# Ten of sixteen key and value units in three fp32r products, with new places for the splits and fills

**Trace summary.** One profiled execution on the slowest core, in us unless ns is written; L12 is line 12 of the kernel. 1 busy time (PEld: TensorE's weight loads), 2 busy tenths in 40 slices (PEclk: granted clock), 3 DMA queues, 4 the chain that ended last, 5 costly groups with the idle time before them and its releaser, 6 DMA issues.

```text
span 183.7 us, 3754 instructions; the slowest of 8 cores (181.1 to 183.7 us)
## 1 busy us (share of the span) xinstructions
PE 173.6 (95%) x1242; PEld 151.8 (83%) x1242; DVE 97.0 (53%) x303; ACT 96.6 (53%) x258; POOL 39.3 (21%) x58
## 2 busy tenths in 40 slices
PE   7899897999999999999999999999988999999894
PEld 7877685888787887987989999988977999988792
DVE  2349940243997225974695557633496454560400
ACT  3157984243689553533365465673345555676250
POOL 4203110061321003784050503501251000000300
PEclk9999999999999999999999999999999999999999
DMA  4899699887998306995000568849300069100000
GB/s 119 249 355 242 197 343 314 306 248 247 265 336 296 129 4 114 284 274 192 0 0 0 116 200 269 274 124 223 123 0 0 0 131 347 41 0 4 0 0 29
DMA packets 16194, 29.36 MB, mean 160 GB/s; under 512 B 1456, under 2 KB 7344, under 8 KB 16176
## 3 DMA queue, kind: packets, MB, share of 16 engines
q1 hardware_dynamic: 15888, 28.97, 52.3%
q10 hardware_dynamic: 288, 0.16, 0.3%
HBM read 29.00 MB, written 0.13 MB: 159 GB/s over the span
## 4 chain that ended last, share of the span: by engine, by line
PE 88%; DVE 4%; issue 3%; ACT 2%; POOL 1%; DVEq 0%; ACTq 0%; POOLq 0%
PE bank L892 13%; PE bank L889 13%; PE quad L1088 8%; PE quad L1101 8%; PE bank L1135 7%; PE bank L1123 7%; PE quad L1110 4%; PE quad L1065 4%; PE bank L1002 4%; PE bank L959 4%; PE bank L1073 4%; PE quad L944 2%; PE bank L974 2%; PE bank L920 2%; PE bank L908 1%
## 5 line engine op out<-in xcount | busy, mean ns | idle before, releaser
L456 ACT ACTIVATE keys<-bank,vec 128x256 f32<-128x256 f32 x32 | 15.2, 474 | 22.7 <-PE bank L889 22.4
L775 DVE TENSOR_REDUCE nm<-quad 128x1 f32<-128x257 f32 x32 | 13.6, 424 | 21.3 <-PE quad L1101 21.0
L564 ACT ACTIVATE pt<-quad 128x256 f32<-128x256 f32 x32 | 12.3, 383 | 20.7 <-PE quad L1110 20.7
L642 DVE TENSOR_TENSOR vals<-bank,v_bias 128x256 f32<-128x256 f32 x32 | 13.3, 416 | 17.1 <-PE bank L892 15.6
L364 POOL TENSOR_TENSOR kv_l<-raw_kv,kv_h 128x512 fp32r<-128x512 f32 x12 | 15.8, 1327 | 29.9 <-DVE kv_h L650 29.9
L892 PE MATMUL bank<-raw_kv,encT 128*128 128x256 f32 x80 | 21.3, 389 | 0.4 <-DVE vals L642 0.4
L889 PE MATMUL bank<-encT,raw_kv 128*128 128x256 f32 x80 | 20.9, 384 | 0.0
L1088 PE MATMUL quad<-hT,raw_q 128*128 128x128 f32 x128 | 19.7, 277 | 0.0
L1135 PE MATMUL bank<-raw_o,c 128*128 128x256 f32 x64 | 19.3, 384 | 0.0
L570 ACT ACTIVATE pr<-quad,nm 128x257 f32<-128x257 f32 x32 | 15.1, 472 | 7.6 <-DVE nm L775 7.6
L1101 PE MATMUL quad<-keys,qT 128*128 128x257 f32 x64 | 19.1, 379 | 0.0
(11 more groups left out here) (108 smaller groups left out, 341.4 us busy)
## 6 DMA issues: line engine op xcount, KB each, us to landing
raw_kv<-in_kv SPq DMA_DIRECT2D x16, 512.0 KB, 10.8
raw_vb<-in_vb SPq DMA_DIRECT2D x16, 256.0 KB, 9.4
raw_q<-in_q SPq DMA_DIRECT2D x16, 256.0 KB, 5.1
raw_o<-in_o SPq DMA_DIRECT2D x16, 256.0 KB, 4.8
w_up<-in_w SPq DMA_DIRECT2D x1, 1024.0 KB, 14.1
w_down<-in_w SPq DMA_DIRECT2D x1, 1024.0 KB, 19.2
w_up<-in_wf SPq DMA_DIRECT2D x4, 256.0 KB, 5.5
w_down<-in_wf SPq DMA_DIRECT2D x4, 256.0 KB, 6.3
```

The source lines that it names most:

```text
L456: act.activation(unit_keys(u)[:, r, 0:S], fill_bank(p)[:, 0:S], ACT.Identity, bias=col("bk", 2 * u + r), scale=1.0).then_inc(f_key, 1)
```

**Timings so far.**

| | before |
|---|---|
| median of 3 runs | 185.43 us (184.07 to 186.48) |
| profiled execution, its own time | 185.47 us |
| its span on the slowest core | 183.7 us (181.1 to 183.7 over the cores) |
| TensorE busy | 173.6 us, 95% of the span |
| VectorE busy | 97.0 us, 53% |
| ScalarE busy | 96.6 us, 53% |
| GpSimd busy | 39.3 us, 21% |
| granted TensorE clock | 1.0 on all cores |

**Reference program.**

```python
# x: (4, 256, 256); enc: (4, 256, 256); all float32
# layer 0: self-attention (16 heads of 16), cross-attention (16 heads of 16), MLP (1024, gelu tanh)
# layer 1: two wide cross-attentions (16 heads of 128), MLP (1024, gelu)
def _cross_attention(q_in, kv_in, wq, bq, wk, bk, wv, bv, wo, bo, bias_k, bias_v):
    qh = (q_in @ wq + bq).reshape(b, q_len, H, K)
    kh = (kv_in @ wk + bk).reshape(b, t, H, K)
    vh = (kv_in @ wv + bv).reshape(b, t, H, K)
    kh = jnp.concatenate([kh, jnp.broadcast_to(bias_k, (b, 1, H, K))], axis=1)
    vh = jnp.concatenate([vh, jnp.broadcast_to(bias_v, (b, 1, H, K))], axis=1)
    logits = jnp.einsum('bqhk,bthk->bhqt', qh, kh) / scale
    weights = jax.nn.softmax(logits, axis=-1)
    ctx = jnp.einsum('bhqt,bthk->bqhk', weights, vh).reshape(b, q_len, H * K)
    return ctx @ wo + bo
x = x + cross_attention(layer_norm(x), enc, ...)   # twice
```

**Patch.** Units 6 to 15, as twenty halves (keys or values weights of a unit), go in three fp32r products. The low part is written over the raw weights themselves (`kv_l` takes the memory of `raw_kv`); the high parts get a ring of six halves, in the memory of the encoder tokens and of the self-attention weights, which are dead once the self-attention values are projected. The encoder is split at the first cast, which is at the end of self-attention. All lists of places are new, and VectorE's casts and GpSimd's subtractions have lists of their own; of the 64 fills, 39 instead of 40 come before the first wide phase, 13 instead of 16 in it and 12 instead of 8 in the last one. LOW_DVE is empty, so VectorE does none of the subtractions for weights. In GpSimd's part `more()` is called at more places.

```diff
-SPLIT_FROM, RING_W = 10, 2
+RING_H = 6
+
+
+SPLIT = ((6, 0), (6, 1), (7, 0), (7, 1), (8, 0), (8, 1), (9, 0), (9, 1), (10, 0), (10, 1), (11, 0), (11, 1), (12, 0),
+    (12, 1), (13, 0), (13, 1), (14, 0), (14, 1), (15, 0), (15, 1))
+LOW_DVE = ()
 LAG1, TAIL1 = 3, 5
 
...
+    "PE": [[3, 0, 1, 0, 2, 1, 0, 1, 0, 0, 1, 0, 1, 1, 1, 0, 0, 1, 1], [4, 0, 1, 2, 1, 1, 0, 1, 0, 0, 1, 0, 1,
+        2, 2, 0, 4, 0, 2, 0, 3], [1, 0, 0, 0, 1, 0, 1, 0, 0, 2, 0, 0, 0, 0, 1, 0, 1, 1, 0, 0, 0, 1, 4], [1,
+        1, 0, 1, 1, 1, 0, 0, 1, 0, 0, 0, 2, 1, 0, 2, 0, 1, 0, 0, 0, 0, 0]],
+    "ACT": [[1, 1, 0, 0, 0, 0, 1, 0, 0, 0, 0, 1, 0, 0, 1, 0, 1, 0, 1, 0], [1, 1, 0, 0, 1, 0, 1, 0, 0, 0, 0, 1,
+        0, 0, 0, 2, 1, 2, 0, 0, 2], [0, 0, 1, 0, 0, 1, 0, 0, 0, 0, 0, 1, 0, 0, 0, 0, 1, 0, 0, 1, 0, 1, 1],
+        [1, 0, 0, 1, 0, 1, 0, 0, 0, 0, 0, 0, 1, 1, 0, 1, 0, 0, 0, 0, 0, 0, 0]],
+    "DVE": [[0, 0, 0, 0, 1, 0, 0, 1, 0, 0, 0, 0, 2, 1, 0, 0, 1, 0], [1, 0, 1, 0, 1, 0, 0, 0, 1, 0, 0, 0, 1, 2,
+        2, 1, 1, 1, 0], [1, 0, 0, 0, 0, 0, 0, 0, 0, 0, 0, 1, 0, 1, 0, 0, 0, 0, 0, 0, 0, 0, 1, 0, 0, 0, 0, 0,
+        0, 0, 0, 0, 0, 0, 1, 0, 0, 0, 0, 0, 0, 1, 0, 0, 0], [1, 0, 1, 0, 1, 0, 0, 0, 0, 0, 0, 0, 0, 0, 1, 0,
+        0, 0, 0, 0, 0, 1, 0, 0, 0, 0, 0, 0, 0, 1, 0, 0, 1, 0, 0, 0, 0, 0, 0, 0, 0, 0, 0, 0, 0, 1]],
+    "POOL": [[0, 0, 1, 0, 0, 1, 0, 0, 3, 0, 1, 0, 0, 0, 0, 0, 1, 0, 0], [1, 0, 0, 1, 0, 0, 1, 0, 0, 1, 0, 0, 0,
+        0, 1, 0, 0, 0, 0, 0, 0, 0, 0, 0, 0, 0], [0, 0, 0, 0, 0, 1, 0, 0, 0], [1, 0, 0, 1, 0, 0, 0, 1, 0]],
+    "DVE, high": [[0, 0, 0, 0, 0, 0, 0, 0, 0, 0, 0, 0, 0, 0, 0, 0, 0, 1], [1, 0, 0, 0, 0, 0, 0, 0, 0, 0, 0, 0, 1, 1,
+        2, 0, 2, 0, 1], [0, 0, 0, 0, 0, 0, 0, 1, 0, 0, 0, 0, 0, 0, 0, 0, 0, 0, 1, 0, 0, 0, 0, 0, 0, 0, 0, 0,
+        0, 1, 0, 1, 0, 0, 1, 0, 0, 3, 0, 0, 0, 0, 0, 0, 0], [0, 1, 0, 1, 0, 0, 0, 0, 0, 0, 0, 0, 0, 0, 0, 0,
+        0, 0, 0, 0, 0, 0, 0, 1, 0, 0, 0, 0, 0, 0, 0, 0, 0, 0, 0, 0, 0, 0, 0, 0, 0, 0, 0, 0, 0, 0]],
+    "POOL, low": [[0, 0, 0, 0, 0, 0, 0, 0, 0, 0, 1, 0, 0, 1, 0, 0, 1, 0, 0], [0, 0, 0, 1, 0, 0, 1, 1, 1, 0, 0, 0, 1,
+        0, 0, 0, 0, 1, 0, 0, 2, 0, 0, 0, 0, 0], [0, 0, 0, 0, 0, 3, 2, 1, 1], [0, 0, 0, 0, 0, 0, 0, 2, 0]],
+}
+POOL_PLACES = 8
 MLP_PARTS = 4
 RING_KV, RING_VB = 8, 4
 RING_Q, RING_O = 8, 7
-
-SPLITS = {2: (12, 0), 3: (12, 1), 6: (13, 0), 7: (13, 1), 10: (14, 0), 11: (14, 1), 16: (15, 0), 17: (15, 1)}
-
-LOWS = ((0, 0, 0), (0, 0, 2), (0, 0), (3, 0, 1), (0, 0, 0))
 
 
 def build(nc, x_in, enc_in, mask_self, mask_cross, consts, vec_in, row_in, w_qkv_in, w_ao_in, w_q_in, w_kv_in,
...
+        kv_l = sb("kv_l", [P, RING_KV, 4 * D], f32r)
...
+        encTh, encTl = sb("encTh", [P, KD, S], f32r), sb("encTl", [P, KD, S], f32r)
         stack.append(ExitStack())
-        enc_tok = sb("enc_tok", [P, KT, D])
-        w_qkv, w_ao = sb("w_qkv", [P, KD, 3 * D]), sb("w_ao", [P, KD, D])
+        enc_tok, w_qkv = sb("enc_tok", [P, KT, D]), sb("w_qkv", [P, KD, 3 * D])
+        stack.pop().close()
+        kv_h = sb("kv_h", [P, RING_H, 2 * D], f32r)
+
+        stack.append(ExitStack())
+        w_ao = sb("w_ao", [P, KD, D])
...
+        def low_part(i):
+
+            u, c = SPLIT[i]
+            return (t[:, u % RING_KV, weights_of(u, c)] for t in (kv_l, raw_kv))
+
+        def lows_before(i, by_dve):
+            return sum((half in LOW_DVE) == by_dve for half in SPLIT[:i])
 
...
-            low_room, split = (n for part in LOWS for n in part), [SPLIT_FROM]
+            low_room = places("POOL, low")
+            lows = (i for i in range(len(SPLIT)) if SPLIT[i] not in LOW_DVE)
 
             def more():
                 for _ in range(next(low_room)):
-                    for c in range(2):
-                        split_lo(split[0], c)
-                    split[0] += 1
+                    split_lo(next(lows))
                 for _ in range(next(room)):
-                    value_bias(filled[0] + 1)
+                    value_bias(filled[0])
                     filled[0] += 1
 
-            def split_lo(u, c):
-                at = weights_of(u, c)
-                pool.wait_ge(kv_hi, 2 * (u - SPLIT_FROM) + c + 1)
-                pool.tensor_tensor(kv_l[:, u % RING_W, at], raw_kv[:, u % RING_KV, at], kv_h[:, u % RING_W, at],
-                                   ALU.subtract).then_inc(kv_lo, 1)
+            def split_lo(i):
+                pool.wait_ge(kv_hi, i + 1)
+                low, weights = low_part(i)
+                pool.tensor_tensor(low, weights, kv_h[:, i % RING_H, :], ALU.subtract).then_inc(kv_lo, 1)
 
...
+            high_room, high = places("DVE, high"), [0]
 
             def more():
+                for _ in range(next(high_room)):
+                    if high[0] == 0:
+                        encoder_high()
+                        encoder_low()
+                    split_hi(high[0])
+                    split_lo(high[0])
+                    high[0] += 1
...
-            def split_hi(u, c):
-                at = weights_of(u, c)
-                dve.wait_ge(d_kv[u % RING_KV], 16 * (u // RING_KV + 1))
-                if u >= SPLIT_FROM + RING_W:
-                    dve.wait_ge(f_mm, 4 * (u - RING_W) + 4)
-                dve.tensor_copy(kv_h[:, u % RING_W, at], raw_kv[:, u % RING_KV, at]).then_inc(kv_hi, 1)
-
-            def split_encoder():
+            def encoder_high():
+                dve.wait_ge(enc_ev, 1)
                 dve.tensor_copy(encTh[:, :, :], encT[:, :, :]).then_inc(enc_hi, 1)
+
+            def encoder_low():
                 dve.wait_ge(enc_hi, 1)
                 dve.tensor_tensor(encTl[:, :, :], encT[:, :, :], encTh[:, :, :], ALU.subtract).then_inc(enc_lo, 1)
+
+            def split_hi(i):
+                u, c = SPLIT[i]
+                if i < RING_H:
+
+                    dve.wait_ge(enc_ev, 1)
+                    dve.wait_ge(a_vmm, 1)
+                else:
+                    v, b = SPLIT[i - RING_H]
+                    dve.wait_ge(f_mm, 4 * v + 3 + b)
+                dve.wait_ge(d_kv[u % RING_KV], 16 * (u // RING_KV + 1))
+                _, weights = low_part(i)
+                dve.tensor_copy(kv_h[:, i % RING_H, :], weights).then_inc(kv_hi, 1)
+
+            def split_lo(i):
+                if SPLIT[i] in LOW_DVE:
+                    dve.wait_ge(kv_hi, i + 1)
+                    low, weights = low_part(i)
+                    dve.tensor_tensor(low, weights, kv_h[:, i % RING_H, :], ALU.subtract).then_inc(kv_lo2, 1)
 
...
-            for u in range(SPLIT_FROM, SPLIT_FROM + RING_W):
-                for c in range(2):
-                    split_hi(u, c)
-            split_encoder()
...
-                    if n < H1:
-                        more()
+                    more()
                     if 1 <= n <= H1:
                         probs(gl - 1)
-                    if n >= H1:
-                        more()
+                    more()
                     if n + 2 < H1:
                         query_out(gl + 2)
-                    if n < H1 and gl in SPLITS:
-                        split_hi(*SPLITS[gl])
...
-                if u >= SPLIT_FROM:
-                    if p % 4 < 2:
-                        pe.wait_ge(kv_lo, 2 * (u - SPLIT_FROM) + p % 2 + 1)
-                    pe.wait_ge(enc_lo, 1)
-                    parts = ((encTh, kv_h), (encTl, kv_h), (encTh, kv_l))
-                    slot = u % RING_W
+                c = p % 2
+                if (u, c) in SPLIT:
+                    i = SPLIT.index((u, c))
+                    by_dve = (u, c) in LOW_DVE
+                    if r == 0:
+                        pe.wait_ge((kv_lo, kv_lo2)[by_dve], lows_before(i, by_dve) + 1)
+                        pe.wait_ge(enc_lo, 1)
+                    high, (low, _) = kv_h[:, i % RING_H, :], low_part(i)
+                    parts = ((encTh, high), (encTl, high), (encTh, low))
                 else:
-                    parts = ((encT, raw_kv),)
-                    slot = u % RING_KV
+                    parts = ((encT, raw_kv[:, u % RING_KV, weights_of(u, c)]),)
```

More of the change, by code:

```diff
@@ L151, in build @@
         vals.append(sb("vals1", [P, SLOTS - EARLY_UNITS, KT, 2 * HD1]))
-        encTh, encTl = sb("encTh", [P, KD, S], f32r), sb("encTl", [P, KD, S], f32r)
-        kv_h, kv_l = sb("kv_h", [P, RING_W, 4 * D], f32r), sb("kv_l", [P, RING_W, 4 * D], f32r)
         quad = ctx.enter_context(nc.psum_tensor("quad", [P, QUAD, 2 * S], f32))
@@ L184, in build @@
         m_up, m_gelu, m_down = sem("m_up"), sem("m_gelu"), sem("m_down")
-        enc_hi, enc_lo, kv_hi, kv_lo = (sem(n) for n in ("enc_hi", "enc_lo", "kv_hi", "kv_lo"))
+        enc_hi, enc_lo, kv_hi, kv_lo, kv_lo2 = (sem(n) for n in ("enc_hi", "enc_lo", "kv_hi", "kv_lo", "kv_lo2"))
         q_scaled, vb_diff, kb, f_mm, f_key, f_val = (sem(n) for n in (
@@ L399, in _ @@
                 layer_norm(c)
-            value_bias(0)
             for a, part in enumerate(PART):
-                more()
+                for _ in range(POOL_PLACES):
+                    more()
                 if a == 0:
```

(18 more changed lines are left out.)

**Forecast.** The prediction took TensorE to bound the kernel: 185.4 us less 2.4 us for 16 cheaper fills gives 183.0 us, plus 0.6 us for casts and zero for the new lists gives 183.6 us, range 181.5 to 186.3 us.

**Outcome.** The edit saved 4.0% of the run time.

| | before | changed | 
|---|---|---|
| median (first measurement, 4 runs each) | 185.86 us | 178.12 us (177.6 to 178.94) |
| ratio, 95% interval | | 0.9603 (0.9524 to 0.9682) |
| ratio measured once more, 95% interval | | 0.9657 (0.9623 to 0.969), 178.48 us against 184.88 us |
| profiled execution, its own time | 185.47 us | 178.94 us |
| its span on the slowest core | 183.7 us | 177.2 us |

What follows compares the result with a forecast made beforehand.

Steps and rivals of the forecast that it cites:

- TensorE is full anyway: Cross-attention and first wide phase: TensorE busy 23.76 of 24 and 47.69 of 48 us, so new lists count as zero.
- the lists only move fills between full stretches: New lists of places: they move fills only between stretches where TensorE is full, counted as zero.
- the form as work: Units 6 to 9, 16 fills on TensorE: three fp32r products save 0.15 us each, 2.4 us, nearly all on the path.
- 0.6 us taken back for casts: Between self-attention and middle MLP: most added VectorE work fits 8 us idle; casts before layer norm's steps cost 0.6 us.
- The forecast's way to the slower side: Cross-attention: stretched casts and late encoder split make TensorE wait some 4 us, ending at 187 us; slower by over 2%: 0.07.

**Why the prediction was wrong.**

The prediction forecast a small gain, 183.6 us with 181.5 to 186.3 as its range; the kernel takes 178.1 us. The direction was right, the size was less than a third of the measured 7.7 us, or of the 6.4 us of the second measurement.

**The main cause.** Over half of the gain is TensorE idle time that the new lists of places took away. (A fill is one tile of 256 columns of keys or values that the wide attentions need later; the lists say where each fill, cast and subtraction stands among the other work.) By the records' start times, TensorE's work at full pace fell from 162.9 to 160.5 us and its idle time from 19.3 to 15.1 us, in a median span of the cores that fell from 182.2 to 175.5 us. Two kernels with the new storage and with units 6 to 9 in float32, one with the old places and one with the new, have median spans of 182.9 and 178.7 us, with the same work. With the places of the two wide phases put back alone the kernel took 182.3 us and had 3.8 us more idle time with the same work; with the places of self-attention put back alone it took 179.9 us. The rest of the gain is the cheaper form of units 6 to 9.

**The step that failed: "TensorE is full anyway".** The prediction counted the new lists as zero, since TensorE was busy for 23.76 of 24 us in cross-attention and for 47.69 of 48 us in the first wide phase, and it took that for the whole kernel. Two things were wrong with it. First, it looked at cross-attention and the first wide phase, and the idle time that went was in the last wide phase (4.1 to 1.7 us) and in self-attention (3.1 to 1.9 us). The list of TensorE's waits in the kernel before has 1.3 us for the queries, 0.7 and 0.2 us for ScalarE's outputs in self-attention and 0.4 us for values. Second, busy time of pipelined products hides gaps. A 256-column record lasts 0.38 us in the profile, and the next starts 0.215 us later when nothing holds it, so a gap of up to 0.16 us after each record leaves no mark in the busy share. The first wide phase of the kernel before was busy for 44.57 of 44.9 us and still had 1.9 us idle. The Trainium skill, in "Perfetto Trace Analysis", section "Identifying the Most-Contended Engine", says that matmul busy time is no good measure of how close a kernel is to its roofline, and names the busy share of weight loads as one measure to use instead. The trace agrees: weight loads covered 36.69 of 43.1 us (85%) of the last wide phase before and 39.47 of 43.6 us (91%) after, while in the first wide phase the share was 91% before and 92% after. In the last wide phase the busy share of the matmuls moved too, from 94% to 98%; it was over the whole span that it hid the gain.

**Moving fills is not neutral.** The prediction held that the lists only move fills between full stretches. Four more fills went to the last wide phase, 2.8 us of work, and it grew by 0.5 us. In the kernel before TensorE did no fill in the third and fourth head of that phase, just when the first heads' softmax had to pass VectorE, and a cast, a value and a scaling met there with GpSimd's subtraction: 1.5 us idle. With unit 15 in float32 in the kernel before, which removes that cast and subtraction, 0.8 us of it stayed. So about half was the collision. The changed kernel has fills in these heads and no such gap; that the other half was the missing fills is argued from this, and no run adds a fill there alone.

**Right in size: the form as work.** The prediction priced the form by the fill. Sixteen fills at 0.86 instead of 0.71 us give 2.4 us, and the sum over the records gives 2.4 us. With units 6 to 9 back in float32 and nothing moved the kernel took 181.9 us, 3.4 to 3.8 us more: 2.4 us of work, 0.7 us of idle time, part of it in self-attention ahead of any fill that differs, and some 0.4 us outside the span of the cores. Why the idle time and the time outside the span came is open. With interactions of this kind the single terms don't add: the form, the wide places and self-attention's places put back one by one cost 3.4, 3.8 and 1.4 us, 8.6 in all against the 6.4 us of the second measurement of the change. One reason shows: with the wide phases' old places behind the other new ones, the first MLP had 1.8 us of idle time where both kernels have 0.9, and the first wide phase 2.7 us where the kernel before had 1.9.

**Wrong on most cores: 0.6 us taken back for casts.** The prediction took back 0.6 us for casts that fall in front of the layer norm's steps. Nine casts, the encoder split and nearly as many subtractions went ahead of the first wide phase, and cross-attention's idle time went from 1.6 to 1.5 us on the median core. On the slowest core of the first profile a cast did cost: it waited for its weights, and TensorE waited 1.3 us for the queries behind it. VectorE and GpSimd still hold each other up there; a cast took 1.07 us beside a subtraction, but TensorE had other work meanwhile. The forecast's way to the slower side, 4 us of TensorE waits in cross-attention, did not come about in this order of work.

**The storage** is worth nothing by itself: with only the storage kept (the low parts over the weights, six halves of high parts) and form and places as before, the kernel was 1.7% slower than before (1.2 to 2.3%), and the median span of the cores 182.9 against 182.2 us.

**What to carry to other kernels.**

Before calling TensorE full, take its records' start times over a phase and subtract the pace at which like records follow each other; the rest bounds what a better order can win, here 19 us of 182 where the page said 95% busy; the change won 4 of them. Look first where a new chain begins (the first heads of a phase): there the kernel before had its longest wait inside a phase, 1.3 us, in heads without a fill, while the first wide phase, with three fills fewer and new places for the rest, had no more idle time than before (1.5 against 1.9 us). In an engine's fixed program, put what waits for a late load behind what others wait for; here a cast ahead of the queries cost one core 1.3 us. And lists that fit together need not fit in part: half-old lists had idle time that neither full set has.

**What the runs showed of the hardware.**

In these traces VectorE and GpSimd take turns rather than slow each other evenly. In the changed kernel (core 0, timeline) the encoder's low part took 0.69 us with GpSimd idle, where it took 1.64 us in the kernel before, and a cast that began under a subtraction ended 0.3 us after it:

```profile
39.20 0.69 DVE L684 TENSOR_TENSOR encTl<-encT,encTh 128x512 fp32r<-128x512 f32 x1
...
41.85 1.26 POOL L389 TENSOR_TENSOR kv_l<-raw_kv,kv_h 128x512 fp32r<-128x512 f32 x1 [5.02 <-DVE kv_h L697]
42.33 1.07 DVE L697 CAST kv_h<-raw_kv 128x512 fp32r<-128x512 f32 x1
```

41.85 + 1.26 = 43.11, and 42.33 + 1.07 = 43.40. The Trainium skill, in "SBUF — State Buffer", section "SBUF: two separate sides", calls the port pair that the two share an exclusive lock that is held for a whole instruction, and the trace agrees in this pair. Over the 20 casts of that core the median is 0.42 us and the longest 1.55 us; the five that took over 0.5 us each end 0.28 or 0.29 us after the end of a GpSimd instruction.

Loads of one program land at different times on different cores, and the slowest core sets the time: in one execution of the kernel with only the storage kept, the addition that needs the rows of output biases started at 41.20 us on core 6 and at 45.12 us on core 7. Why that load was late there the runs don't show.

A gap of TensorE behind such a load can cost more than its length. On core 7 of that execution TensorE waited 3.25 us, to 47.04 us; from 47.6 us on its granted clock was 0.50 (1.2 instead of 2.4 GHz) for 3.4 us, and a float32 fill took 1.71 us instead of 0.86. Two cores of the run with unit 15 in float32, with gaps of 2.5 and 2.6 us, show the same 3.4 us at 0.50. So does core 3 of the run with self-attention's old places, from 24.5 us on, behind two waits of 0.9 and 0.7 us, so the length of one wait doesn't tell. In the profiles of the kernel before and of the changed kernel, where no wait of TensorE is over 1.6 us, no core has such a stretch.
